# Attention and feed-forward kernel on eight cores: the order of two branches, of the first decision and of three looks

## The chip, the cores and the metric

The kernel runs on all 8 cores of one Trainium2 chip (cores 0 to 3 on one die, 4 to 7 on the other), each with its own four of the 32 batches. The metric is device time in microseconds of the slowest core, median over runs.

## The reference

For each batch, 112 latent rows of width 256 attend to 375 context rows (16 heads of 64), then comes a feed-forward block of width 1024 with ternary weights:

```python
lat, ctx = layernorm(layernorm(x), w, b), layernorm(context, w, b)
q, k, v = lat @ Wq, *split(ctx @ Wkv)            # 16 heads of 64
attn = softmax(clip(q k^T * 64**-0.5, -11, 11))
x = x + (attn v) @ Wo + bo
h = silu(ln(x) @ w1.T * s1) * (ln(x) @ w2.T * s2)
h = gelu(h @ h1.T * s);  h = gelu(h @ h2.T * s)
x = x + h @ w3.T * s3
```

w1, w2, h1, h2 and w3 hold only -1, 0 and 1.

## The kernel before

**Work.** A core does its four batches (e = 0 to 3), with a pair of heads as the unit of the attention: 32 pairs g, in eight groups of four, the steps t = 0 to 7 of every engine's program. On TensorE `group(t)` computes, in this order: the row sums (S) and the attention times V (P) of step t - 1, the scores of the step's four pairs (`qk`), then the projections V and K for later steps, the output projection W, and transposes. Each engine has its order written out by hand, and they wait for each other on semaphores. What stands in the list `USERS` gives the numbers that the waits count to.

**Banks.** The eight PSUM banks are dealt out by hand. The scores of pair g take the two banks of slot g mod 3 (`slot_bank`), so pair g waits until the exp of pair g - 3 has read its own. Units K, V, Q, S and P take turns in two banks (`RING`), so the third V product of a step waits for ScalarE's copy of the first.

**ScalarE** does in a step: looks (below), the four exps, the rounded head of the attention's output, the copies of V and K, and further looks. **VectorE** takes the reciprocal of the sums, normalises, clips the four exps, and does the layer norms. **GpSimd** adds up the exps over the chunks of keys. Values that must be precise go through TensorE as two or three rounded parts ("head" and "tail").

**Two paths.** The feed-forward weights are exact in the short float format (F32R) if their low 16 bits are zero, as those of ternary weights are. The kernel finds this out at run time. A *look* reads 1024 words' low halves of each row of a weight and accumulates them; there are 12 early looks (w1, w2, h1), done by ScalarE (`look_early`, line 993, an ACTIVATE and an ACTIVATION_READ_ACCUMULATOR each), and 10 late ones (h2, w3) by VectorE. How many early looks stand in a step ahead of its exps is `LOOKS_BEFORE`, how many behind its copies `LOOKS_BEHIND`. `look_for_low_bits(i)` reduces them, `sum_low_bits(i)` adds over the partitions with a one-column product into the bank of unit ("Z", i), `set_inexact(i)` writes the result, at most 1, to `inexact`. TensorE's sequencer then loads it into a register and branches:

```python
pe.wait_ge(inexact_set, 1)
low = pe.value_load(inexact[0:1, 0:1])
with pe.If(low < 1):
    feed_forward(exact=True)
with pe.Else():
    feed_forward(exact=False)
```

`feed_forward` holds all that TensorE does behind step 7: `last_attention_and_first_products`, then the second decision, of the same form, and `last_products` (the last hidden layer N and the output layer F). The exact path gives weights and activations to TensorE as F32R; the general path gives both as float32, which this trace shows as two MATMUL and two LDWEIGHTS rows for each product (the scores are such products). With the inputs of this case both decisions find nothing (0) and the exact path runs.

**The end.** VectorE scales and adds the four output tiles, ScalarE issues a store for each (line 1113) and waits for all four.

**Other transfers.** SyncE's queue issues the loads. When the V products of step 7 are ready it issues h2 (8 transfers of 512 KB), and when all scores are done, w3.

Of the kernel before, what the change touches and what calls it, by code (L numbers as in the profile page):

```python
# [65 lines left out]
GROUPS = E * PAIRS // GROUP  # L66
LAST_PAIRS = 2
PAIRS_OF = [list(range(GROUP * t, GROUP * (t + 1))) for t in range(GROUPS)]
FINAL = PAIRS_OF[-1][-LAST_PAIRS:]
# [1 line left out]
NORM_AT = {0: 1, 2: 2, 4: 3}  # L71
VECTOR_ROOTS = (0, 1)
ROWS_AT = {5: 0, 6: 1}
LOOKS_BEFORE = {5: 2, 7: 3}
LOOKS_BEHIND = {4: 2, 5: 3, 6: 2}
FIRST_KEYS = GROUP + 2
COPY, COPY_LANES = 512, 3
# [12 lines left out]
def keys_of(t):  # L90

    e, half = divmod(t + 1, 2)
    return [(e, GROUP * half + n) for n in range(FIRST_KEYS - GROUP if t == 0 else 0, GROUP)] if t + 1 < GROUPS else []


def queries_of(t):
    return list(range(GROUP, PAIRS)) if t == 0 else []


def values_of(t):  # L100

    e, half = divmod(t, 2)
    return [(e,) + hc for hc in (V_HIGH if half else V_LOW)] if t else []


def output_of(t):

    return [t // 2 - 1] if t and t % 2 == 0 else []
# [7 lines left out]
def rows_of(t):  # L116

    return [ROWS_AT[t]] if t in ROWS_AT else []


def users_of_group(t):

    users = [("S", t - 1), ("P", t - 1)] if t else []
    users += [("QK", g) for g in PAIRS_OF[t]]
    values = [("V",) + u for u in values_of(t)]
    if t == GROUPS - 1:
        values.insert(0, ("Z", 0))
    users += values + [("K",) + u for u in keys_of(t)] + [("Q", m) for m in queries_of(t)]
    users += [("W", e) for e in output_of(t)] + [("X", e, k) for e in turns(t) for k in range(KC)]
    return users + [("T", e) for e in rows_of(t)]  # L130

# [33 lines left out]
def slot_bank(g, n):  # L165

    return RINGS + 2 * (g % SLOTS) + n


def banks_of(user):  # L170

    if user in PROLOGUE:
        return [PROLOGUE.index(user) % 8]
    if user in RING:
        return [RING.index(user) % RINGS]
    if user[0] == "QK":
        return [slot_bank(user[1], n) for n in range(2)]
    if user[0] == "X":
        return [slot_bank(PAIRS_OF[2 * user[1] - 1][2], user[2])]
    if user == ("Z", 0):  # L180
        return [slot_bank(FINAL[0] - 1, 0)]
    if user == ("W", E - 1):
        return [slot_bank(FINAL[1] + 1, 1)]
    if user == ("T", E - 1):
        return [slot_bank(FINAL[1], 1)]
    if user == ("T", E - 2):
        return [slot_bank(FINAL[1] + 1, 0)]
    if user[0] == "W":
        return [slot_bank(PAIRS_OF[2 * user[1] + 3][0], 0)]
    if user[0] == "T":  # L190
        return [slot_bank(PAIRS_OF[user[1] + 6][0], 1)]
    return [FF_BANKS[FF_UNITS.index(user) % 8]]
# [89 lines left out]
def program(nc, io, out):  # L282
    ff_copy = nc.dram_tensor("ff_copy", [P, FF_COLS], F32, kind="Internal").ap()
    with ExitStack() as ctx:
# [175 lines left out]
        with nc.Block() as block:  # L460
# [125 lines left out]
            def _(pe):  # L586
# [119 lines left out]
                def pv(t):  # L706
                    e, half = divmod(t, 2)
                    ps = open_unit(("P", t))
                    for hc in V_HIGH if half else V_LOW:
                        wait_emptied(pe, ("V", e) + hc, "A")  # L710
                    for n, g in enumerate(SUMMED_OF[t]):
                        pe.wait_ge(clipped, g + 1)
                        for c in range(SC):
                            for h in range(2):
                                last = nc.tensor.matmul(ps[h * D:(h + 1) * D, n * NQ:(n + 1) * NQ], v[0:KEYS_IN[c], c, 2 * (g % PAIRS) + h, :],  # L715
                                                        probs[0:KEYS_IN[c], g % PROBS, h, c, :], start=c == 0, stop=c == SC - 1)
                    last.then_inc(unit_ready, 1)
# [43 lines left out]
                def sum_low_bits(i):  # L761

                    ps = open_unit(("Z", 0)) if i == 0 else open_ff(("Z", i))
                    pe.wait_ge(low_ready, i + 1)
                    nc.tensor.matmul(ps[0:1, 0:1], low_seen[:, i:i + 1], ones[:, 0:1], start=True, stop=True).then_inc(unit_ready, 1)
# [15 lines left out]
                def group(t):  # L781
                    if t:
                        sum_rows(t - 1)
                        pv(t - 1)
                    for g in PAIRS_OF[t]:
                        qk(g)
                    if t == 1:
                        pe.wait_ge(tails["VH"], 1)
                    if t == GROUPS - 1:
                        sum_low_bits(0)  # L790
                    for unit in values_of(t):
                        project_v(*unit)
                    for unit in keys_of(t):
                        if t == 0:
                            pe.wait_ge(tails["K%d" % (unit[1] // 2)], 1)
                        project_k(unit[0], (unit[1],))
                    for m in queries_of(t):
                        pe.wait_ge(wq_cuts[m // 2], 1)
                        project_q(m)
                    for e in output_of(t):  # L800
                        project_o(e)
                    for e in turns(t):
                        transpose_ctx(e)
                    for e in rows_of(t):
                        transpose_rows(e)
# [66 lines left out]
                def last_products(exact):  # L872
                    w_of, x_of = views(exact)
                    hidden("N", h2_tile, act_b, MIDDLE, w_of, x_of)
                    ps = [open_ff(("F", r)) for r in range(E)]

                    def down(r, k):
                        for i in range(2):
                            made = nc.tensor.matmul(ps[r][0:NQ, 0:DIM], x_of(act_a[i][:, k, r * NQ:(r + 1) * NQ]),  # L879
                                                    w_of(w3_tile[:, k, :]), start=k + i == 0, stop=k == HC - 1 and i == 1)  # L880
                        return made

                    for k in range(HC // 2):
                        pe.wait_ge(hidden_ready, LAST + k + 1)
                        for r in range(E):
                            down(r, k)
                    pe.wait_ge(hidden_ready, LAST + HC)
                    for r in range(E):
                        for k in range(HC // 2, HC):
                            last = down(r, k)  # L890
                        last.then_inc(unit_ready, 1)
# [27 lines left out]
                def feed_forward(exact):  # L919

                    last_attention_and_first_products(exact)
                    pe.wait_ge(inexact_set, 2)
                    pe.wait_ge(h2_in, 16 * HC)
                    pe.wait_ge(w3_in, 16)
                    late_low = pe.value_load(inexact[0:1, 1:2])
                    with pe.If(late_low < 1):
                        last_products(exact=True)
                    with pe.Else():
                        last_products(exact=False)

                pe.wait_ge(inexact_set, 1)
                low = pe.value_load(inexact[0:1, 0:1])
                with pe.If(low < 1):
                    feed_forward(exact=True)
                with pe.Else():
                    feed_forward(exact=False)

            @block.scalar
            def _(act):
# [177 lines left out]
            def _(dve):  # L1117
# [216 lines left out]
                for t in range(GROUPS):  # L1334
                    if t and rows_of(t - 1):
                        tail_rows(rows_of(t - 1)[0])
                    if t:
                        reciprocal_of_sums(t - 1)
                        norm_o(t - 1)
                        for e in turns(t - 1):  # L1340
                            split_ctx(e)
                    if t == GROUPS - 1:
                        look_for_low_bits(0)
                    for g in PAIRS_OF[t]:
                        if g == FINAL[1]:
                            set_inexact(0)
                        clip(g)
                    if t:
                        tail_of_o(t - 1)
                    if t in NORM_AT:  # L1350
                        normalise_ctx(NORM_AT[t])
                    if t == 0:
                        tail("VH")
                    if t == 1:
                        for half in range(2):
                            cut_wo(half)
                    if t + 1 in NORM_AT:
                        ctx_stats(NORM_AT[t + 1])
                    if t % 2 and t > 1:
                        normalise_rows(t // 2 - 1)  # L1360
                    for e in output_of(t):
                        finish(e)
# [104 lines left out]
```

## Time and profile before

| what | value |
|---|---|
| median of 3 runs | 232.97 us (232.52 to 233.36) |
| the profiled execution | 232.55 us, span of the slowest core 230.7 us |
| spans of the 8 cores | 228.0 to 230.7 us |
| TensorE busy | 223.3 us, 97% (2270 MATMUL, 2270 LDWEIGHTS) |
| VectorE, ScalarE, GpSimd busy | 153.6, 110.2, 58.5 us |
| mean granted TensorE clock | 0.993 to 1.000 by core |

The profile is of core 3, the slowest. Its times run from the first instruction's start. A matmul's duration is from its start to its modelled end, and overlaps the next one's; the distance of two starts is what it costs. PE is TensorE's multiply, PEld its weight load, and a q behind a name means the engine's sequencer. The time reported for a run is longer than the span by what lies before its first and behind its last instruction.

### The profile page before, as it was taken

What the parts mean: (1) busy time and instruction counts of PE and PEld (TensorE: products, weight loads), DVE (VectorE), ACT (ScalarE), POOL (GpSimd) and SP (SyncE); (2) the same over time, 40 slices, a digit from 0 to 9 for tenths busy, and PEclk for the clock granted to TensorE, in tenths of its full rate; (3) what the DMA queues carried; (4) which work ended last, traced back from release to release, by engine and by line L of the source; (5) the groups of instructions that cost most, each with busy time, mean ns of one, the idle gap of its engine ahead of it and who ended that gap; (6) DMA issues with size and microseconds to landing.
All of it is one profiled execution on the core that took longest, in us unless ns stands there. A gap on an engine that the chain in (4) does not pass through costs nothing.

```text
span 230.7 us, 5480 instructions; the slowest of 8 cores (228.0 to 230.7 us)
## 1 busy us (share of the span) xinstructions
PE 223.3 (97%) x2270; PEld 205.8 (89%) x2270; DVE 153.6 (67%) x299; ACT 110.2 (48%) x197; POOL 58.5 (25%) x106
## 2 busy tenths in 40 slices
PE   7999999999999999999999999999999999999990
PEld 7888899898899898998998997999999989999990
DVE  4898599997607979439876089957999731333242
ACT  2568686643524636488486686129651221212200
POOL 1000090398840785601809105000000000000000
PEclk9999999999999999999999999999999999999998
DMA  5999768876657877767865000899100000000002
GB/s 124 259 357 302 227 176 150 150 158 155 141 170 234 205 239 207 219 159 155 164 171 138 0 3 4 210 289 342 74 0 0 0 4 0 0 0 0 3 21 64
DMA packets 13099, 30.43 MB, mean 132 GB/s; under 512 B 1424, under 2 KB 2960, under 8 KB 12816
## 3 DMA queue, kind: packets, MB, share of 16 engines
q1 hardware_dynamic: 12416, 29.45, 48.6%
q10 hardware_dynamic: 656, 0.59, 0.9%
q8 instruction: 20, 0.33, 0.6%
q14 instruction: 7, 0.06, 0.1%
HBM read 29.58 MB, written 11.99 MB: 180 GB/s over the span
## 4 chain that ended last, share of the span: by engine, by line
PE 89%; DVE 4%; POOL 4%; issue 1%; POOLq 0%; DVEq 0%
PE banks L606 34%; PE banks L813 27%; PE banks L690 8%; PE banks L715 7%; PE banks L879 3%; PE banks L590 3%; PE banks L702 3%; POOL sums L555 2%; POOL sums L558 2%; DVE rden L1197 1%; PE banks L614 1%; PE banks L734 1%; PE banks L725 1%; PE banks L757 0%; DVE ctxT_lo L1150 0%
## 5 line engine op out<-in xcount | busy, mean ns | idle before, releaser
L555 POOL TENSOR_TENSOR sums<-probs 128x224 f32<-128x224 f32 x30 | 24.3, 809 | 72.4 <-DVE probs L1191 69.8
L1109 ACT ACTIVATE full<-banks,smalls 128x448 f32<-128x448 f32 x16 | 10.0, 635 | 39.3 <-PE banks L813 39.3
L1004 ACT ACTIVATE probs<-banks 128x672 f32<-128x672 f32 x32 | 20.9, 736 | 14.5 <-PE banks L690 14.4
L1197 DVE RECIPROCAL rden<-banks 128x448 f32<-128x448 f32 (+1 forms) x8 | 22.3, 2781 | 4.9 <-PE banks L702 4.9
L1191 DVE TENSOR_SCALAR probs<-probs 128x672 f32<-128x672 f32 x32 | 22.6, 746 | 4.1 <-ACT probs L1004 3.1
L558 POOL TENSOR_TENSOR sums<-sums,probs 119x224 f32<-119x224 f32 x30 | 23.5, 782 | 2.4
L813 PE MATMUL banks<-b_lo,h 128*128 128x448 f32 x64 | 23.4, 365 | 0.0
L813 PE MATMUL banks<-b_hi,h 128*128 128x448 f32 x64 | 23.4, 365 | 0.0
L813 PE MATMUL banks<-a_hi,ff_early 128*128 128x448 f32 x64 | 23.3, 364 | 0.0
L813 PE MATMUL banks<-a_lo,ff_early 128*128 128x448 f32 x64 | 23.2, 362 | 0.0
L957 ACT COPY keys<-banks 128x375 f32<-128x375 f32 x32 | 15.1, 474 | 15.6 <-PE banks L606 15.5
L690 PE MATMUL banks<-q_full,keys 64*64 64x112 f32 x768 | 21.3, 260 | 0.0
L961 ACT COPY v<-banks 128x512 f32<-128x512 f32 x24 | 14.1, 588 | 13.8 <-PE banks L606 13.8
L690 PEld LDWEIGHTS banks<-q_full,keys 64*64 64x64 f32 x768 | 18.9, 133 | 2.0 <-issue 0.6
L606 PE MATMUL banks<-ctxT_hi,wkv_hi 128*128 128x376 f32 x60 | 20.4, 339 | 0.0
L606 PE MATMUL banks<-ctxT_lo,wkv_hi 128*128 128x376 f32 x60 | 20.1, 335 | 0.0
L606 PE MATMUL banks<-ctxT_hi,wkv_lo 128*128 128x376 f32 x60 | 20.1, 335 | 0.0
L606 PE MATMUL banks<-wkv_hi,ctxT_hi 128*128 128x512 f32 x48 | 19.5, 407 | 0.0
L606 PE MATMUL banks<-wkv_lo,ctxT_hi 128*128 128x512 f32 x48 | 18.8, 391 | 0.0
L715 PE MATMUL banks<-probs,v 128*64 128x112 f32 x360 | 18.7, 259 | 0.0
L606 PE MATMUL banks<-wkv_hi,ctxT_lo 128*128 128x512 f32 x48 | 18.7, 390 | 0.0
L715 PEld LDWEIGHTS banks<-probs,v 128*64 128x64 f32 x360 | 17.7, 136 | 0.0
(166 smaller groups left out, 483.4 us busy)
## 6 DMA issues: line engine op xcount, KB each, us to landing
ff_copy<-in_ff_dram SPq DMA_DIRECT2D x44, 256.0 KB, 5.0
ff_early<-ff_copy SPq DMA_DIRECT2D x12, 512.0 KB, 4.6
h<-ff_copy SPq DMA_DIRECT2D x8, 512.0 KB, 10.1
ctx_in<-in_ctx_dram SPq DMA_DIRECT2D x3, 384.0 KB, 14.0
raw_q<-in_wq_dram SPq DMA_DIRECT2D x4, 256.0 KB, 9.4
raw_o<-in_wo_dram SPq DMA_DIRECT2D x1, 1024.0 KB, 14.1
w<-ff_copy SPq DMA_DIRECT2D x1, 1024.0 KB, 15.6
raw_kv_K<-in_wkv_K_dram SPq DMA_DIRECT2D x3, 256.0 KB, 9.3
```

Of the source, the lines that this page charges most:

```text
L555: nc.gpsimd.tensor_tensor(total, p[:, :, 0, :], p[:, :, 1, :], ALU.add).then_inc(half_summed, 1)
L558: nc.gpsimd.tensor_tensor(total[some], total[some], p[some, :, 2, :], ALU.add).then_inc(chunks_summed, 1)
L606: last = nc.tensor.matmul(out, a, b, start=start and n == 0, stop=stop and n == len(passes) - 1)
L690: last = nc.tensor.matmul(banks[first:first + HALF, slot_bank(g, h), c * NQ:(c + 1) * NQ], keys[rows, m, c * SP_ + first:c * SP_ + first + ...
L715: last = nc.tensor.matmul(ps[h * D:(h + 1) * D, n * NQ:(n + 1) * NQ], v[0:KEYS_IN[c], c, 2 * (g % PAIRS) + h, :], probs[0:KEYS_IN[c], g % ...
L813: made = nc.tensor.matmul(ps[:, cols], w_of(w[:, k, m * P:(m + 1) * P]), x_of(part[i][:, k, cols]), start=first and i == 0, stop=last and ...
L957: nc.scalar.copy(keys[:, m, 0:SK], bank(("K", e, m))[:, 0:SK]).then_inc(act_emptied, 1)
L961: nc.scalar.copy(v[:, c, 8 * half:8 * half + 8, :], bank(("V", e, half, c))[0:SP_, :].rearrange("p (h d) -> p h d", d=D)).then_inc(act_emp ...
L1004: nc.scalar.activation(probs[:, g % PROBS].rearrange("p h c n -> p h (c n)"), banks[0:SP_, first:first + 2, 0:SC * NQ], ACT.Exp).then_inc( ...
L1109: nc.scalar.activation(full[:, m % 2, :], bank((name, m))[:, 0:ROWS], ACT.Gelu, scale=s[:, m:m + 1]).then_inc(act_emptied, 1)
L1191: nc.vector.tensor_scalar(p, p, float(np.exp(-CLIP)), float(np.exp(CLIP)), ALU.max, ALU.min).then_inc(clipped, 1)
L1197: nc.vector.reciprocal(rden[:, cols], bank(("S", t))[:, cols]).then_inc(rden_ready, 1)
```

## The change

1. The branches are turned round: the general path stands first (`If(low > 0)`), the exact path in the `Else`, at both decisions.
2. In the last step (t = 7) the first decision's parts move. On TensorE the one-column product Z goes from behind the four pairs' scores to ahead of them, and its result from a bank of pair 29's slot to one of pair 30's. On VectorE the reduction goes ahead of the reciprocal, and `set_inexact(0)` from before the last clip to right behind the reciprocal.
3. Three of ScalarE's looks move from ahead of the exps of step 7 to ahead of those of step 6.

```diff
-LOOKS_BEFORE = {5: 2, 7: 3}
+LOOKS_BEFORE = {5: 2, 6: 3}
 LOOKS_BEHIND = {4: 2, 5: 3, 6: 2}
...
     users = [("S", t - 1), ("P", t - 1)] if t else []
+    if t == GROUPS - 1:
+        users.append(("Z", 0))
     users += [("QK", g) for g in PAIRS_OF[t]]
...
     if user == ("Z", 0):
-        return [slot_bank(FINAL[0] - 1, 0)]
+        return [slot_bank(FINAL[0], 1)]
...
                         pv(t - 1)
+                    if t == GROUPS - 1:
+                        sum_low_bits(0)
                     for g in PAIRS_OF[t]:
                         qk(g)
                     if t == 1:
                         pe.wait_ge(tails["VH"], 1)
-                    if t == GROUPS - 1:
-                        sum_low_bits(0)
...
-                    with pe.If(late_low < 1):
+                    with pe.If(late_low > 0):
+                        last_products(exact=False)
+                    with pe.Else():
                         last_products(exact=True)
-                    with pe.Else():
-                        last_products(exact=False)
...
-                with pe.If(low < 1):
+                with pe.If(low > 0):
+                    feed_forward(exact=False)
+                with pe.Else():
                     feed_forward(exact=True)
-                with pe.Else():
-                    feed_forward(exact=False)
...
+                    if t == GROUPS - 1:
+                        look_for_low_bits(0)
                     if t:
                         reciprocal_of_sums(t - 1)
+                        if t == GROUPS - 1:
+                            set_inexact(0)
                         norm_o(t - 1)
                         for e in turns(t - 1):
                             split_ctx(e)
-                    if t == GROUPS - 1:
-                        look_for_low_bits(0)
                     for g in PAIRS_OF[t]:
-                        if g == FINAL[1]:
-                            set_inexact(0)
                         clip(g)
```

## Rows read from the trace of the kernel before

**Rows 1.** The page, core 3: instruction queue; chain's share by engine.
```profile
q8 instruction: 20, 0.33, 0.6%
...
PE 89%; DVE 4%; POOL 4%; issue 1%; POOLq 0%; DVEq 0%
```
**Rows 2.** Timeline of ScalarE, steps 6 and 7: start, duration, what [idle before].
```profile
117.58 1.06 ACT L993 ACTIVATE seen<-ff_early 128x1024 bf16<-128x1024 uint16 x1
...
118.76 1.06 ACT L993 ACTIVATE seen<-ff_early 128x1024 bf16<-128x1024 uint16 x1
...
120.05 2.60 ACT L1004 ACTIVATE probs<-banks 128x672 f32<-128x672 f32 x4
...
136.87 0.19 ACT L993 ACTIVATION_READ_ACCUMULATOR seen<-ff_early 128x1 f32 x1
137.37 2.60 ACT L1004 ACTIVATE probs<-banks 128x672 f32<-128x672 f32 x4 [0.32 <-PE banks L690]
...
140.79 0.59 ACT L961 COPY v<-banks 128x512 f32<-128x512 f32 x1 [0.37 <-PE banks L606]
```
**Rows 3.** Instructions of line 447 (waits for a bank) in 120.75 to 120.95.
```profile
L447 PEldq EVENT_SEMAPHORE  x1: 51/51/51, 120.8 to 120.8; - x1
```
**Rows 4.** The chain in order of time: start, us, what.
```profile
119.17 2.56 PE banks L690 x96
...
136.49 2.56 PE banks L690 x96
...
217.76 7.54 PE banks L879 x64
```
**Rows 5.** Timeline of VectorE, step 7.
```profile
134.22 2.96 DVE L1197 RECIPROCAL rden<-banks 128x448 f32<-128x448 f32 x1 [0.16 <-PE banks L702]
137.27 0.62 DVE L1206 TENSOR_TENSOR oT<-banks,rden 128x448 f32<-128x448 f32 x1
```
**Rows 6.** TensorE's sequencer by line: ns min/median/max, first and last start.
```profile
L932 PEldq TENSOR_LOAD <-inexact x1: 495/495/495, 141.4 to 141.4; - x1
...
L933 PEldq COMPARE_BRANCH  x1: 95/95/95, 142.0 to 142.0; - x1
...
L926 PEldq COMPARE_BRANCH  x2: 65/1776/3486, 188.6 to 223.0; - x2
```
**Rows 7.** Timeline of TensorE behind the two decisions.
```profile
143.42 0.32 PE L702 MATMUL banks<-sums,ones 128*64 128x112 f32 x2
...
191.65 0.37 PE L813 MATMUL banks<-b_hi,h 128*128 128x448 f32 x1
```
**Rows 8.** Windows: length, busy (count) by engine, clock, DMA share, GB/s.
```profile
142.00:188.55 46.55, 46.41 (x322) 43.32 (x321) 37.32 (x76) 17.96 (x32) 0.07 (x1) 1.00 0.38 114
188.55:223.00 34.45, 34.45 (x192) 32.33 (x191) 10.53 (x21) 6.25 (x10) 0.00 (x0) 1.00 0.00 1
190.00:215.59 25.59, 25.59 (x129) 23.72 (x128) 7.79 (x16) 4.97 (x8) 0.00 (x0) 1.00 0.00 1
```
**Rows 9.** DMA queues in 189 to 191: packets, MB, share of 16 engines.
```profile
q8 instruction: 1, 0.02, 3.1%
```
**Rows 10.** Stores' us to landing, min/median/max: core 3's last, core 6's last two.
```profile
DMA to landing us min/median/max: 4.0/4.0/4.0
...
DMA to landing us min/median/max: 2.0/2.1/2.2
```
**Rows 11.** DMA queues of core 3 in 227.8 to 230.
```profile
q8 instruction: 1, 0.02, 2.6%
q10 hardware_dynamic: 8, 0.01, 2.2%
```
**Rows 12.** Windows: core 0; core 3; line 590 (warm-ups) on core 3, its columns PE, PEld.
```profile
227.60:229.20 1.60, 0.00 (x0) 0.00 (x0) 0.00 (x0) 0.00 (x0) 0.00 (x0) 0.50 0.09 24
...
227.60:229.20 1.60, 0.00 (x0) 0.00 (x0) 0.00 (x0) 0.00 (x0) 0.00 (x0) 1.00 0.06 15
...
2.00:5.00 3.00, 3.00 (x16) 3.00 (x16) 1.00 0.85 206
```

More of the change, by code:

```diff
@@ L123, in users_of_group @@
     users = [("S", t - 1), ("P", t - 1)] if t else []
+    if t == GROUPS - 1:
+        users.append(("Z", 0))
     users += [("QK", g) for g in PAIRS_OF[t]]
-    values = [("V",) + u for u in values_of(t)]
-    if t == GROUPS - 1:
-        values.insert(0, ("Z", 0))
-    users += values + [("K",) + u for u in keys_of(t)] + [("Q", m) for m in queries_of(t)]
+    users += [("V",) + u for u in values_of(t)] + [("K",) + u for u in keys_of(t)] + [("Q", m) for m in queries_of(t)]
     users += [("W", e) for e in output_of(t)] + [("X", e, k) for e in turns(t) for k in range(KC)]
@@ L1341, in _ @@
                             split_ctx(e)
-                    if t == GROUPS - 1:
-                        look_for_low_bits(0)
                     for g in PAIRS_OF[t]:
-                        if g == FINAL[1]:
-                            set_inexact(0)
                         clip(g)
```

## The prediction, made before the changed kernel had run

> **What bounds the kernel now.** I read the page's totals and its chain first: TensorE is busy 97% of the span and carries 89% of the chain [rows 1]. So a time saved or lost elsewhere counts only where TensorE stands still for it, or behind its last product. Then came the timeline of ScalarE at the two places where the three looks leave and arrive [rows 2], TensorE's own wait there [rows 3, 4], the rows of TensorE's sequencer at both decisions [rows 6, 7], and the end of the span, where only the stores are left [rows 10, 11].
>
> **Three looks, a step sooner.** In step 7 the looks end at 137.06 (136.87 + 0.19) and the first exp starts at 137.37, when its scores come [rows 2]: there they fill time in which ScalarE waits anyway, and taking them away gives nothing. In step 6 there is no such time. The looks that stand there already end at 119.9, and the exps start at 120.05 [rows 2]. Three more, at the pitch of 1.18 between 117.58 and 118.76, are 3.55 us straight ahead of the exps. Who waits: the score banks are three slots, so the fourth pair of the step (27) takes the slot of the first (24). TensorE's wait for it ended at 120.8, when the first exp ended (120.05 + 0.74), and the engine came to pair 27 at 119.17 + 3 x 0.64 = 121.09 [rows 3, 4]. The cover is thus 0.2 to 0.3 us. With the first exp 3.55 us later, TensorE stops before pair 27 for that less 0.25, and with 0.1 of restart **3.4 us** (bounds 3.1 and 3.6). Everything else of TensorE is queued behind it, so the loss is not given back. VectorE's clips and GpSimd's sums slide by the same and have room: the sums are wanted a whole projection phase later.
>
> **First decision ahead of the last scores.** Its work stays the same: a one-column product, a reduction, a minimum and a memset change places. On VectorE they now stand around the reciprocal (134.22, 2.96 us long), ahead of the normalisation at 137.27 [rows 5]. The product's bank is now one of pair 30's, whose wait ends with the minimum at about 137.4; TensorE reaches pair 30 at 136.49 + 0.12 + 2 x 0.64 = 137.9 [rows 4]. Price 0, bounds 0 and 0.4 if the minimum is late. And it brings nothing: the sequencer loads the flag at 141.4 [rows 6], right behind ScalarE's first copy of V (140.79 + 0.59 = 141.38 [rows 2]), which frees the bank of the third V product. The load stands behind that product in both kernels, so an earlier flag waits longer and no more.
>
> **General path first.** The weights are ternary, so both decisions go to the exact path. Now it stands right behind the branch, and the branches cost 95 and 65 ns. But line 926 has a second row, at 223.0: the jump over the general path. It took 3,486 ns [rows 6]. The instruction queue brought 20 packets in 0.33 MB, 16 KB each [rows 1], one for some 256 instructions (129 products and 128 loads between two of them [rows 8]). I read the jump's time as the wait for the packet with its target. In the changed kernel both exact paths are reached by such a jump, and the one at the end is gone.
>
> Jump 1 would hold the sequencer to 142.0 + 3.49 = 145.5; the engine now starts the next sums at 143.42 [rows 6, 7]. 145.5 + 0.1 - 143.4 = **2.2 us**. Jump 2 would run from 188.6 to 192.05, and the engine runs out where the last hidden layer starts, 191.65 [rows 6, 7]. With 0.1 of restart **0.5 us**. Bounds of both: nothing, if the targets are there already, and 0.2 more each.
>
> The Trainium skill ("Advanced Engine Details and Errata", Control Flow Timing) gives about 108 ns for a compare-and-branch. The rows agree where the branch falls through and not where it jumps; with 108 ns both terms would be 0 and the sum 2.7 us less.
>
> The end: the last store took 4.0 us from issue to landing on this core; on core 6 the last two took 2.0 and 2.2 [rows 10]. From 227.8 on the DMA queues show one instruction packet and eight small ones of the stores [rows 11]. I read it as the block behind the target of the end jump, which holds one DMA engine while that engine's share of the last store waits. Without the end jump nothing is fetched there, and the landing should be that of core 6, 4.0 - 2.0 = **-2.0 us** (bounds 0 and -2.3).
>
> Sum so far: 3.4 + 0 + 2.2 + 0.5 - 2.0 = +4.1.
>
> **What the stalls bring with them.** (a) The clock. TensorE's last product ends at 217.76 + 7.54 = 225.3 [rows 4]. In 227.6 to 229.2 the granted clock is 0.50 on core 0 and still 1.00 on core 3 [rows 12]: some cores fall to the lower level (1.2 GHz) after little more than 2 us of rest, some not before 4. A stop of 3.4 us lies between, and the time is that of the slowest of eight cores, so I count one fall. At the start the lower level can be seen in the warm-ups, one in 188 ns (16 in 3.00 us, in 2 to 5 [rows 12]), so it lasts some 4 us; half of 3.8 us is lost, **1.9** (bounds 0 and 4, with a second fall behind jump 1). (b) The block behind the target. The path between the decisions is 322 products and 321 loads and the 28 or so that are queued, 671 in all; the last layers are 192 and 191 and three waits, 387 [rows 8]. On the general path each feed-forward product is two. Between the decisions those are 4 x 23 of the gates and 128 of the hidden layer, so 440 instructions more, and 384 more in the last layers. Target 1 then lies about 671 + 440 + 771 + 387 = 2,270 instructions behind its branch. With blocks of 256, and a boundary a few instructions behind decision 2 (a packet in 189 to 191 [rows 9]), this is some 60 into a block and 200 ahead of its end; target 2 is about 35 ahead of one. 200 instructions last 5.8 us there. The next block would be asked for at 145.5, when the late weights fill the DMA engines, and in that stage I expect it twice as late as the target itself, 7.6 us: **1.8 us** (bounds 0 and 3.1). Behind jump 2, 35 instructions last 3.5 us and the DMA engines are idle: 0 (up to 1.3).
>
> Total: 4.1 + 1.9 + 1.8 = +7.8. The profiled execution took 232.55 (its span of 230.7 and 1.9 around it), the median is 232.97, 0.4 above. Added to the median: **240.8 us**.
>
> **Rivals.** *Bare terms* (no fall of the clock, next block in time): 232.97 + 4.1 = 237.1, from 236.2 to 238.6. For it: core 3's clock outlasted a longer rest, and the count of blocks assumes that nothing pads the code. *Cheap jumps* (targets loaded already): 3.4 - 2.0, with or without the 1.9 of the clock: 234.4 to 236.3. Against it: 3,486 ns for a jump over 771 instructions, and target 1 is three times as far. *Scores' wait hidden*: 2.7 - 2.0, and up to 3.7 behind jump 1: 233.7 to 237.4; against it, a wait that ended with the very exp that is moved [rows 3]. *All at its dearest*: over 243.5. *The other side*: the instruction packet at the end is what counts, -2.0: 231.0. It decides once the stalls ahead of it are under 1.3 together; by the rows they are 6.1, so the scores' wait and most of jump 1 would both have to vanish. *No change*: the end just pays for what is left of them.
>
> **How the numbers follow.** Forecast (the four terms with one or both companions, 238.6 to 243.5): 0.50. Bare terms 0.24. Cheap jumps 0.07. Scores' wait hidden 0.06. Over 243.5: 0.04. The end alone 0.05. No change 0.04. The range 235.8 to 243.5 holds the first two and half of the next two, 0.8; within the forecast alone it is 238.6 to 243.5. A measurement of this kernel tells 0.3% (0.7 us) from nothing. Faster 0.05, same 0.04, slower 0.91.
>
> **What would show it.** Six looks in a row ahead of the exps of step 6, and a gap of 3 us or more on TensorE before the last pair of that step; two branches of some 3.5 us and none at the end; a gap of 2 us ahead of the last sums and of 0.5 ahead of the last hidden layer; a granted clock of 0.50 behind a gap on some cores; a gap of 1 to 3 us within the output projection of the last batch; last stores that land 2.1 us behind their issue. I am wrong if the branches stay under 0.2 us, if pair 27 does not wait, or if the stores land as late as now.

## The result and the profile after

The changed kernel takes **242.49 us** (median of four runs, 239.96 to 243.22) against 232.97 for the kernel before, run on the same chip: ratio 1.0375, with a 95% interval of 1.0342 to 1.0408. By the medians it is 9.5 us slower, by that ratio 8.7; forecast were 7.8, within a range that reached to 10.5. Runs in which one whole die shows a lower clock than the other, or that lie over 1.5% above the fastest of their kernel, are left out of this comparison and of the ratios that follow.

The first view is the list of cores (span, mean granted clock). The time is that of the slowest.

```profile
core 2: 237.0 us, clock 0.993
core 3: 240.4 us, clock 0.977
core 4: 237.4 us, clock 0.986
core 5: 239.2 us, clock 0.986
...
```

In the kernel before, the cores were within 2.7 us and the medians of the two dies were 230.3 and 230.5. Now those medians are 237.6 and 237.9, which is +7.3 and +7.4. Core 3 is another 2.8 behind, and it has the lowest clock. That already says that two things have to be explained: what every core pays, and what the slowest one pays more.

**Six looks in a row.** The timeline of ScalarE, step 6 (start, duration, what, [idle before]), answers to [rows 2]:

```profile
122.35 1.06 ACT L992 ACTIVATE seen<-ff_early 128x1024 bf16<-128x1024 uint16 x1
123.32 0.19 ACT L992 ACTIVATION_READ_ACCUMULATOR seen<-ff_early 128x1 f32 x1
123.41 1.95 ACT L1003 ACTIVATE probs<-banks 128x672 f32<-128x672 f32 x3
```

Six looks stand in a row from 116.44 to 123.51, and the first exp starts at 123.41; it was at 120.05. TensorE's timeline in the same stretch and at both decisions:

```profile
119.15 1.96 PE L689 MATMUL banks<-q_full,keys 64*64 64x112 f32 x72
124.27 1.40 PE L689 MATMUL banks<-q_full,keys 64*64 64x112 f32 x24 [3.16 <-ACT probs L1003]
...
149.21 0.39 PE L605 MATMUL banks<-wkv_hi,ctxT_lo 128*128 128x512 f32 x1
153.24 0.60 PE L701 MATMUL banks<-sums,ones 128*64 128x112 f32 x8 [3.64 <-issue]
...
202.85 0.36 PE L812 MATMUL banks<-a_lo,ff_early 128*128 128x448 f32 x1
203.50 0.44 PE L812 MATMUL banks<-b_hi,h 128*128 128x448 f32 x1 [0.29 <-issue]
```

Pair 27 waits 3.16 us for the exp of the first pair of its step, and its own 24 products then take 1.40 us; the same 24 take 0.81 us where the clock stayed up (core 6 in the first experiment below). Ahead of the sums and ahead of the last hidden layer the engine waits for "issue", that is for no semaphore: its sequencer had nothing to give it. The sequencer's own rows, by line, answer to [rows 6]:

```profile
L931 PEldq TENSOR_LOAD <-inexact x1: 500/500/500, 147.6 to 147.6; - x1
...
L932 PEldq COMPARE_BRANCH  x1: 4945/4945/4945, 148.1 to 148.1; - x1
...
L925 PEldq COMPARE_BRANCH  x1: 3379/3379/3379, 200.0 to 200.0; - x1
```

Two branches are long now and there is none at the end. On the other seven cores the first took 3,405 to 4,005 ns; the second took 3,275 to 3,879 over all cores. On every core the first one ends 1.4 to 1.6 us behind the end of the first instruction packet that starts after it, on core 3 too, where that packet came late: this bears out the reading that the jump waits for it. The stores at the end (answer to [rows 10]), and VectorE at the moved decision (answer to [rows 5]):

```profile
L1112 ACTq DMA_DIRECT2D out_dram<-x_n x4: 323/323/346, 235.4 to 238.2; - x4
...
DMA to landing us min/median/max: 1.8/1.8/1.8
```
```profile
140.34 2.96 DVE L1196 RECIPROCAL rden<-banks 128x448 f32<-128x448 f32 x1
...
143.38 0.06 DVE L1294 MEMSET idle<- 1x1 f32 x1
143.47 0.62 DVE L1205 TENSOR_TENSOR oT<-banks,rden 128x448 f32<-128x448 f32 x1
```

The flag is ready at 143.44 and is loaded at 147.6, so 4.2 us of its earliness are spent waiting. The load still stands right behind ScalarE's first copy of V (147.50, against the 147.6 of the load). No store lands late. The *tail*, from the end of VectorE's last instruction to the end of the span, is 2.25 to 2.31 us on all eight cores; in the kernel before it was 3.9 to 4.5 on seven of them and 2.4 on core 6.

**Where the 9.7 us of core 3's span went.** The chain in order of time (start, us, what) lets the two kernels be compared piece by piece. First pieces of the kernel before that were not shown, then the same pieces after:

```profile
121.73 11.33 PE banks L606 x66
...
139.17 4.32 PE banks L606 x18
...
145.18 1.16 PE banks L715 x24
...
147.84 2.89 PE banks L606 x24
...
154.30 30.78 PE banks L813 x168
```
```profile
125.67 13.52 PE banks L605 x66
...
145.29 4.32 PE banks L605 x18
...
155.59 2.22 PE banks L714 x24
...
159.31 2.82 PE banks L605 x24
...
165.70 30.78 PE banks L812 x168
```

| point on core 3 | before | after | shift | what was added since the point above |
|---|---|---|---|---|
| scores of pair 27 start | 121.09 | 124.27 | 3.18 | wait for the exps |
| projections of step 6 end | 133.06 | 139.19 | 6.13 | 2.95: slower products |
| V of step 7 starts | 139.17 | 145.29 | 6.12 | 0: the moved decision |
| first sums behind decision 1 | 143.42 | 153.24 | 9.82 | 3.70: jump 1 |
| output projection starts | 147.84 | 159.31 | 11.47 | 1.65: slower products |
| the long piece of the feed-forward (168 products) starts | 154.30 | 165.70 | 11.40 | about 0 |
| last hidden layer starts | 191.65 | 203.50 | 11.85 | 0.45: jump 2 |
| last product ends | 225.30 | 237.21 | 11.91 | 0.06 |
| end of the span | 230.7 | 240.4 | 9.7 | -2.2: the end |

The slower products are the clock. Windows of core 3 (length, busy and count of PE, PEld, DVE, ACT, POOL, then the granted clock):

```profile
123.50:130.30 6.80, 6.04 (x35) 4.82 (x36) 4.28 (x5) 3.63 (x7) 5.32 (x7) 0.50 0.27 78
...
154.20:157.70 3.50, 3.50 (x43) 3.50 (x41) 2.66 (x3) 0.00 (x0) 0.00 (x0) 0.51 1.00 323
```

Core 3 worked at the lower level (1.2 GHz) for 6.8 us behind the first stop and for another 3.4 behind the second. The same 24 products of line 714 took 2.22 us there and 1.16 in the kernel before. On six of the other seven cores the clock fell behind the first stop too (3.4 us long on four, 6.8 on two); it fell behind the second on cores 2 and 6.

One companion that was forecast shows itself on other cores only. Core 1, TensorE's timeline at the end of the output projection:

```profile
157.97 0.28 PE L605 MATMUL banks<-wo_hi,oT_lo 128*112 128x256 f32 x1
159.77 0.42 PE L812 MATMUL banks<-f_hi,ff_early 128*128 128x336 f32 x1 [1.52 <-issue]
```

Again the engine waits for "issue", 1.80 us from start to start; cores 0 and 7 have 1.01 there. None of the cores whose clock had fallen behind the second stop (2, 3, 6) has it, and cores 4 and 5 have neither. What tells them apart is the next instruction packet: where there is a gap, the products go on 1.3 to 1.6 us behind that packet's end (158.46 on core 1), and on the other five cores the packet had ended 1.5 to 4.6 us before the engine came to the place.

### The profile page after: what moved, and what is told of

It is laid out like the page before. It is cut to its first block, busy times and chain, and to the rows that moved or that the text cites. A ratio compares the mean times of both kernels' runs of the same rounds, so it can differ in the third digit from the quotient of the medians.

```text
span 240.4 us, 5479 instructions; the slowest of 8 cores (237.0 to 240.4 us)
## 1 busy us (share of the span) xinstructions
PE 228.2 (95%) x2270; PEld 209.5 (87%) x2270; DVE 154.0 (64%) x299; ACT 110.6 (46%) x197; POOL 58.4 (24%) x106
## 4 chain that ended last, share of the span: by engine, by line
PE 87%; DVE 5%; ACT 4%; issue 2%; POOL 0%; ACTq 0%; POOLq 0%; DVEq 0%
PE banks L605 35%; PE banks L812 26%; PE banks L689 8%; PE banks L714 7%; PE banks L878 3%; PE banks L589 3%; PE banks L701 3%; ACT seen L992 2%; PE banks L613 1%; DVE wkv_lo L1299 1%; PE banks L724 1%; DVE x_n L1183 1%; DVE x_stats L1171 1%; PE banks L733 0%; DVE ctxT_lo L1165 0%
## 5 line engine op out<-in xcount | busy, mean ns | idle before, releaser
L689 PE MATMUL banks<-q_full,keys 64*64 64x112 f32 x768 | 22.0, 264 | 3.2 <-ACT probs L1003 3.2
L605 PE MATMUL banks<-wkv_hi,ctxT_hi 128*128 128x512 f32 x48 | 20.5, 428 | 0.0
L714 PE MATMUL banks<-probs,v 128*64 128x112 f32 x360 | 19.9, 268 | 0.0
L605 PE MATMUL banks<-wkv_lo,ctxT_hi 128*128 128x512 f32 x48 | 19.7, 410 | 0.0
L605 PE MATMUL banks<-wkv_hi,ctxT_lo 128*128 128x512 f32 x48 | 19.4, 405 | 0.0
L714 PEld LDWEIGHTS banks<-probs,v 128*64 128x64 f32 x360 | 18.9, 142 | 0.0
```

What stands on the lines that cost most here:

```text
L605: last = nc.tensor.matmul(out, a, b, start=start and n == 0, stop=stop and n == len(passes) - 1)
L689: last = nc.tensor.matmul(banks[first:first + HALF, slot_bank(g, h), c * NQ:(c + 1) * NQ], keys[rows, m, c * SP_ + first:c * SP_ + first + ...
```

## The experiments

**Only the looks.**

```diff
-LOOKS_BEFORE = {5: 2, 7: 3}
+LOOKS_BEFORE = {5: 2, 6: 3}
```

> The kernel before with only the three looks moved ahead of the exps of step 6. Theory (the first exp gates the fourth pair's scores, and the stop brings the clock down on some cores): a gap of 3.1 to 3.4 us on TensorE before pair 27, a granted clock of 0.50 behind it on several cores, no gain anywhere: 232.97 + 3.3 + 1.7 to 3.4 = 238.0 to 239.7. Rival 1 (the stop costs its own length and the fallen clock is hidden behind other engines): 236.3. Rival 2 (the looks are hidden and the whole loss of the changed kernel comes from its branches): 233.0.

238.2 us against 233.04, ratio 1.0221 (1.0201 to 1.0242): +5.2. On every core pair 27 starts 3.42 us behind the product before it. Core 1 and core 6:

```profile
124.14 1.40 PE L690 MATMUL banks<-q_full,keys 64*64 64x112 f32 x24 [3.16 <-ACT probs L1004]
```
```profile
123.70 0.81 PE L690 MATMUL banks<-q_full,keys 64*64 64x112 f32 x24 [3.16 <-ACT probs L1004]
...
123.50:126.80 3.30, 3.10 (x34) 2.60 (x35) 3.09 (x4) 2.96 (x6) 2.46 (x4) 1.00 0.18 56
```

The same stop, to a hundredth, and only one of the two clocks falls: core 6 keeps 1.00 and ends at 232.4 us, core 1 is at 0.50 for 6.8 us and ends at 236.5. In this profile the clock fell on five of eight cores (6.8 us on three, 3.4 on two). The stop alone is thus worth about 3 us and the clock the rest, and the rest is what the slowest core has. The end jump is still there, with its late landing: six of the eight tails are 3.5 to 4.6 us.

**One and two looks instead of three.**

```diff
-LOOKS_BEFORE = {5: 2, 7: 3}
+LOOKS_BEFORE = {5: 2, 6: 1, 7: 2}
```

> The kernel before with one of the three looks moved to step 6 and two left in step 7. Theory: the cover of 0.25 us is gone and the rest of one look is lost, 1.18 - 0.25 + 0.1 = 1.0 us, and a stop this short leaves the clock up on all cores: 234.0. If a short stop brings the clock down too: 235.5 or more. If one look is hidden: 233.0. Together with the run that moves all three, this tells the part that goes with the length of the stop from the part that comes with the clock.

233.71 against 233.04 (eight runs), ratio 1.0025 (1.0007 to 1.0043): +0.7, with no fall of the clock.

```profile
122.10 0.81 PE L690 MATMUL banks<-q_full,keys 64*64 64x112 f32 x24 [0.80 <-ACT probs L1004]
```

A look is 1.18 us, the stop 0.80: about 0.4 of each first look was covered, where the prediction read a cover of 0.2 to 0.3. With two looks:

```diff
-LOOKS_BEFORE = {5: 2, 7: 3}
+LOOKS_BEFORE = {5: 2, 6: 2, 7: 1}
```

> The kernel before with two of the three looks moved to step 6. Theory (length of the stop, and from some 2 us on a fallen clock on part of the cores): a gap of 2.2 to 2.3 us before pair 27, 233.0 + 2.1 = 235.1 if all clocks stay up, and since the gaps of 2.4 to 2.9 us at the first decision brought it down on four of eight cores, more likely a granted clock of 0.50 on some cores here too: 236.5 to 237. Rival (a fallen clock needs the whole 3.4 us): 235.1, mean granted clock 0.99 or more on all cores.

Three runs of 237.47 to 240.17; ratio 1.0168 with a wide interval, 1.0037 to 1.03, as this chip was less steady (its runs of the kernel before go from 233.1 to 236.5). The slowest core, core 1:

```profile
124.97 1.08 PE L690 MATMUL banks<-q_full,keys 64*64 64x112 f32 x24 [1.98 <-ACT probs L1004]
```

A stop of 2.0 us, and the clock fell for 3.4 us on five of the eight cores. Core 1 has a stop of 1.77 us at 108.4 besides, which this edit did not make: there the two looks ahead of the exps of step 5 end late, as they do on single cores of other runs. So the price of two looks is known only loosely. Stops of 0.8, 2.0 and 3.2 us thus cost 0.7, some 4 (loosely) and 5.2: not a straight line.

**Only the branches** turned round, both decisions and looks where they were.

```diff
-                    with pe.If(late_low < 1):
-                        last_products(exact=True)
-                    with pe.Else():
+                    with pe.If(late_low > 0):
                         last_products(exact=False)
+                    with pe.Else():
+                        last_products(exact=True)
...
-                with pe.If(low < 1):
-                    feed_forward(exact=True)
-                with pe.Else():
+                with pe.If(low > 0):
                     feed_forward(exact=False)
+                with pe.Else():
+                    feed_forward(exact=True)
```

> The kernel before with only the two branches turned round (looks and first decision as before). Theory: jump 1 of 3.3 to 4 us, of which 2.2 to 2.7 stand open, jump 2 open by 0.5 to 1.1, and the stores land 2.1 us behind their issue instead of 4.0: 232.97 + 2.5 + 0.7 - 2.1 = 234.1; with the block behind target 1 late by 1 to 1.8 us, or the clock down on one core, 235.1 to 236.0. Rival (the gain at the end is not the branches' doing, the landing stays at 4.0): 236.2 to 238. Rival 2 (jumps hidden): 231 to 233.

235.6 against 233.04, ratio 1.0124 (1.0088 to 1.0159): +2.6. Both jumps are there and all tails are 2.25 to 2.31. Its core 3, then its core 5, TensorE's timeline behind decision 1, each with the sequencer's row of the branch:

```profile
146.16 0.60 PE L702 MATMUL banks<-sums,ones 128*64 128x112 f32 x8 [2.49 <-issue]
154.78 0.42 PE L813 MATMUL banks<-f_hi,ff_early 128*128 128x336 f32 x1 [1.40 <-issue]
...
L933 PEldq COMPARE_BRANCH  x1: 3815/3815/3815, 142.2 to 142.2; - x1
```
```profile
146.11 1.01 PE L702 MATMUL banks<-sums,ones 128*64 128x112 f32 x8 [2.33 <-issue]
...
L933 PEldq COMPARE_BRANCH  x1: 3656/3656/3656, 142.3 to 142.3; - x1
...
146.00:149.50 3.50, 3.39 (x37) 3.42 (x39) 2.34 (x3) 0.00 (x0) 0.00 (x0) 0.51 0.98 255
```

Core 3 kept its clock and has the second gap. Core 5 fell to 0.51, did 37 products where core 3 did 70 in the same stretch, and had no second gap: it came to the end of the block later, when the next one was there. Three cores (1, 3, 4) show the gap alone, four (0, 2, 5, 6) the low clock alone, core 7 neither, none both. The prediction added the two companions; behind the same jump none of the 24 cores of three kernels (the changed one, this one, and the first branch alone) has both.

**One branch at a time.** Second decision only (the first half of that diff):

> The kernel before with only the second branch turned round. Theory: a jump of 3.3 to 3.8 us at the second decision, of which 0.5 to 0.9 stand open on TensorE, no gain at the end (the exact path still ends with a jump over the general one of the first branch, so instruction packets still meet the last store, tail as before, 3.9 to 4.5 us behind VectorE's last instruction on most cores): 233.04 + 0.7 = 233.7. If the count of instructions is right to 20, this jump also lands just ahead of a block's end, and a second gap of 1 to 3 us follows within 40 instructions: 234.5 to 236. Rival (the branches' order at the second decision is what frees the end): tail of 2.3, 231.6.

Two runs, 235.44 and 234.51, against 232.5 to 233.5 for the kernel before; too few for an interval. Core 1, TensorE's sequencer at the branch, and the engine:

```profile
L926 PEldq COMPARE_BRANCH  x1: 3473/3473/3473, 188.5 to 188.5; - x1
...
192.26 0.44 PE L813 MATMUL banks<-b_hi,h 128*128 128x448 f32 x1 [0.45 <-issue]
195.62 0.47 PE L813 MATMUL banks<-b_hi,h 128*128 128x448 f32 x1 [1.06 <-issue]
```

Here jump 2 brings two gaps: its own, 0.6 to 1.1 us from start to start over the cores, and 2.8 to 3.4 us later one of 0.9 to 1.4 us, where the block behind the target's is late. The end keeps its jump, as that one leaves the first decision's exact path, and tails of 3.8 to 5.0 us on seven cores. With both branches turned there is no such second gap: the code between has moved, and with it, by the count, the place of the target in its block (argued, not tested).

First decision only (the second half):

> The kernel before with only the first branch turned round. Theory: jump of 3.3 to 4 us at the first decision, 2.3 to 2.7 of it open, then the block behind the target late by 1 to 1.7 us at the end of the output projection on the cores whose clock stays up, or a fallen clock on the others; the end still has a jump (over the general last layers, 771 instructions) with its packets, tail as before: 233.04 + 2.5 + 1.5 = 237.0 (236 to 238). Rival (a far target is no dearer than none, all of it is hidden): 233.0.

238.01, 235.75 and 236.44, ratio 1.0133 (1.007 to 1.0196). The first branch takes 3.4 to 3.9 us, the second 80 ns, and the jump at the end 3.2 to 3.9 again, with tails of 2.3 to 6.1 us.

**Only the early decision**, moved as in the change on both engines, with the exact path first and the three looks given to VectorE (behind its other work of step 6), so that they stand ahead of no exp.

```diff
-LOOKS_BEFORE = {5: 2, 7: 3}
+LOOKS_BEFORE = {5: 2}
+VECTOR_LOOKS = 3
...
+                    if t == GROUPS - 1:
+                        look_for_low_bits(0)
                     if t:
                         reciprocal_of_sums(t - 1)
+                        if t == GROUPS - 1:
+                            set_inexact(0)
...
+                    if t == 6:
+                        for n in range(EARLY_LOOKS - VECTOR_LOOKS, EARLY_LOOKS):
+                            look(n, early[:, n * LOOK:(n + 1) * LOOK])
```

> The changed kernel's move of the first decision ahead of the last scores, with the exact path first in both branches as before, and with the three looks given to VectorE in step 6, where it waits 7.9 us for the output projection. Theory: the loads of the flags and the branches stay where they are, TensorE has no gap, 233.0 (232.5 to 233.5). Rival (the product's new bank makes TensorE wait for VectorE's minimum ahead of pair 30): a gap there and 233.4 to 234. Rival 2 (the early decision is worth something by itself): under 232.3.

Ratio 1.0003 (0.9972 to 1.0035). VectorE and the sequencer on core 5:

```profile
137.59 0.08 DVE L1294 TENSOR_SCALAR inexact<-banks 1x1 int32<-1x1 f32 x1
...
L932 PEldq TENSOR_LOAD <-inexact x1: 499/499/499, 141.9 to 141.9; - x1
```

The flag is ready 4.1 us ahead of its load; it is neither gain nor loss.

**No branches at all.** The general path and both branches are left out, and `feed_forward(exact=True)` and `last_products(exact=True)` are called straight; the flags are still worked out and loaded. This is a bound, and no kernel for other weights.

```diff
-                    with pe.If(late_low < 1):
-                        last_products(exact=True)
-                    with pe.Else():
-                        last_products(exact=False)
+                    last_products(exact=True)
```

and the same for the first branch.

> The kernel before without its general path: both branches and the general feed-forward code are left out, the exact path follows straight on, looks and decision values are still computed. Theory (the end jump's instruction packets hold back the last store on one DMA engine): no instruction packet after 222 us, last landing 2.0 to 2.2 us behind the issue instead of 4.0, 232.97 - 2.1 = 230.9, the two branches themselves being worth 0.1 at most. Rival (the late landing belongs to the fourth store as such, or to the end of the program): 232.9, landing still near 4.0.

230.9, ratio 0.991 (0.9885 to 0.9935): -2.1. All eight tails are 2.25 to 2.31 us, the stores as in the changed kernel, and no instruction packet comes behind 217:

```profile
L1107 ACTq DMA_DIRECT2D out_dram<-x_n x4: 323/323/347, 224.3 to 227.0; - x4
...
DMA to landing us min/median/max: 1.8/1.8/1.8
```

So nearly all that the two branches cost in the kernel before is the last store, held up by the fetch behind the end jump. The packets of the kernel before show how: on core 3 the instruction packet starts at 228.18 and takes 0.90, and the last eight packets of the store stand between 229.07 and 229.8. On all seven cores with the late landing the last eight start within 0.02 us of the instruction packet's end. On core 6, where the packet ran from 227.16 to 228.46, none of the store's waits for it.

**Can the end be had without the jumps ahead?** The jump stays at the end, and TensorE's program comes to it later: it waits for two of VectorE's four output tiles.

```diff
                 def last_products(exact):
...
+                    if exact:
+                        pe.wait_ge(summed, 2)
```

> The kernel before, and TensorE waits for two of the four output tiles (VectorE's second sum, about 224.3) before it jumps over the general path at its end. Theory (what costs is that the packet of the block behind the jump's target falls among the last store's transfers): the jump starts 1.3 us later, its first packet meets only the earlier stores, its second comes at 228.7 or later, when all has landed; tail of 2.3 to 2.5 on most cores, 231.0 (230.8 to 231.6). Rival (the end jump costs by its length, or the packets count and not their time): 233.0 or more, up to 234.3.

231.5, ratio 0.9961 (0.9931 to 0.999): the fastest version that keeps both paths. On the slowest core, core 5, the jump starts at 224.8 (223.0 in [rows 6]) and the last stores land within 3.2 us:

```profile
L928 PEldq COMPARE_BRANCH  x2: 65/2086/4106, 189.0 to 224.8; - x2
```
```profile
L1115 ACTq DMA_DIRECT2D out_dram<-x_n x4: 322/334/1109, 223.9 to 226.7; - x4
...
DMA to landing us min/median/max: 1.8/2.5/3.2
```

The jump runs to 228.9, the last store lands at 229.3 and the span ends at 229.7. So the stores still end the span, and TensorE is only 0.4 us ahead of them. A repetition on the less steady chip:

> The same kernel as in the run with the wait for two tiles, to tell its gain better. Theory: 231.4 to 231.7, a ratio of 0.993 to 0.996 to the kernel before, and still 0.5 us above the kernel without a general path, since TensorE comes out of the jump 4 us later. Rival (the earlier result was chance): 233.0.

Ratio 0.9947 (0.9889 to 1.0005), the same within its interval. Waiting for all four tiles:

```diff
+                    if exact:
+                        pe.wait_ge(summed, 4)
```

> The kernel before, and TensorE waits for all four output tiles (226.2) before it jumps over the general path at its end. Theory (it is the packet's place among the transfers): now the jump's first packet, at about 227.1, falls among the last store's transfers and holds up its share on one DMA engine, and TensorE itself comes to the end only at 226.2 + 3.5 and what follows; 232.5 to 233.5, so the gain of the wait for two tiles is gone. Rival (any wait ahead of the jump helps, since it keeps the sequencer from fetching early): 231.5.

Ratio 1.0048 (0.9994 to 1.0102). The jump starts at 226.1 or later, takes 3.85 to 4.1 us, and all tails are 4.2 to 4.5 us. This is too late twice over: TensorE comes out of the jump at 230.0 or later, and the jump's packet meets the last store again, which lands in 3.5 to 3.9 us.

**The changed kernel with a longer lead for jump 1.** Looks on VectorE, and the third V product of step 7 behind the decision in both paths, so that the load of the flag no longer waits for the copy of V.

```diff
-                    for unit in values_of(t):
+                    for unit in values_of(t)[:2 if t == GROUPS - 1 else None]:
...
+                    project_v(*values_of(GROUPS - 1)[2])
```

> The changed kernel with its two costs attacked: the three looks are VectorE's in step 6, and the third V product of step 7 stands behind the first decision, inside both paths, so that the flag's load no longer waits for ScalarE's copy of V. Theory: no gap in step 6; the load comes at about 138.9 instead of 141.4, the jump ends at 143.1, the engine runs out at 141.9, so 1.2 to 1.5 us stay open (2.5 to 2.9 before); then 0.6 to 1.1 at the second decision and the gain of 2.1 at the end: 233.0 + 1.3 + 0.8 - 2.1 = 233.0, up to 234.5 with the block behind the target late. Rival (the load is held by the queue and comes no sooner): 235.6, as with the branches alone.

Ratio 1.0074 (1.0007 to 1.0141). The early flag is used now: the branch starts at 139.35 to 140.5. But it takes 4.0 to 4.9 us. The packet of the code in sequence is fetched just before the target's or into it, and the target's takes 1.5 to 2.1 us where it took 0.9 to 1.4. The gap, 1.7 to 2.5 us, is only some 0.5 us shorter than the 2.4 to 2.9 of the kernel with the branches alone, so the 233.0 that was expected, no loss, was missed.

## Why the prediction was right, and which sizes were off

Direction and mechanisms were as written; the time was under-forecast by 1.7 us, and two of the terms did not meet on the slowest core as the sum had them. That the total came as near is in part luck: on core 3 the clock cost 2.7 us more than forecast and jump 1 cost 1.5 more, and the 1.8 of (b) was not there. By its steps:

- **Looks, +3.4.** Measured 3.2 on TensorE (3.16 idle), on all eight cores with the looks alone and on seven in the changed kernel; on core 5, which an earlier stop of 0.7 us had set back, it was 2.9. The cover was 0.4 instead of 0.25.
- **Early decision, 0.** Right: 0 on core 3 between the projections and V, and 1.0003 by itself. The reason given, a load that stands behind the copy of V, is seen in both kernels.
- **Jump 1, +2.2.** Too small. The engine's loss, gap less the usual 0.32 between the last V product and the sums, is 2.2 to 2.8 us on seven cores (2.1 to 2.6 with the branches alone) and 3.7 on core 3. The jump itself is 3.4 to 4.0 us rather than the single 3,486 ns of [rows 6], and once 4.9. On core 3 the packet with the target came 2.2 us after the branch began and on the others 0.9 to 1.6; why is open. The upper bound of +0.2 rested on one row of one jump, made while the DMA engines were otherwise idle.
- **Jump 2, +0.5.** Measured 0.45 on core 3, 0.13 to 0.95 over all cores.
- **The end, -2.0.** Measured -2.2: shown from three sides, with no jump at the end (changed kernel and branches alone), with no branch at all, and with the jump kept and delayed. With no fetch beside it the store lands in 1.8, not in the 2.0 of core 6.
- **(a) The clock, +1.9.** This is the term that was mis-sized most. Its 3.8 us at the lower level rest on no row shown ([rows 12] give the pitch of the warm-ups for 3.0 us, not when the level changed); measured were 3.4 or 6.8. For the looks alone the sum held, +5.2 measured and 3.4 + 1.9 forecast, though there too the slowest core was down for 6.8 us. In the whole change core 3 paid 2.95 behind the first stop, where the low clock lasted 6.8 us and not 3.8, and 1.65 behind jump 1: 4.6 together. The text had a second fall as its upper bound, 4, but counted one because "the time is that of the slowest of eight cores"; by that same reason it should have counted more. Which core falls differs at an identical stop, so the more stops there are, the likelier it should be that one of the eight has them all. The four runs agree with that in part: in the fastest, 239.96, no core is under a mean clock of 0.986, and in the other three the slowest has 0.977 to 0.979. But it is core 3 all three times, which chance alone hardly explains.
- **(b) The block behind target 1, +1.8.** It is there, as a gap of 1.0 to 1.8 us from start to start, but on three cores only and not on the slowest. Its size was worked out with a slip: twice the 3.49 us of the jump is 7.0 and not 7.6, which makes 1.2 instead of 1.8. The count put the end of the block 200 instructions behind the target; the gap stands between the output projection and the first product behind it, some 219 instructions behind. The count was good; adding (b) to the clock's fall was not, since a core whose clock fell comes late enough to find the block. On cores 4 and 5 the packet came early enough without that.

Core 3's own terms are 3.18 + 2.95 + 3.70 + 1.65 + 0.45 + 0.06 - 2.2 = +9.8 (the shifts give 9.7). The looks alone and the branches alone make 5.2 + 2.6 = 7.8, and the whole change 9.5; as ratios 1.0221 x 1.0124 = 1.035, still within the interval of 1.0375. So an interaction of the parts is likely from core 3's two low stretches (10.2 us together), but the timed runs alone do not prove one.

The Trainium skill ("Runtime: NRT & Kernel Launch", Instruction fetch mechanics) says that a taken branch whose target is not in the current window forces a fetch of the target's page before execution can go on. Every run here agrees: 3.2 to 4.9 us where the branch jumps, 65 to 95 ns where it falls through, with one 16 KB packet about 1 us behind the start of most jumps. The 108 ns that the Trainium skill ("Advanced Engine Details and Errata", Control Flow Timing) gives for a compare-and-branch would have made both jumps free; here only the branch that falls through comes near them, with its 65 to 95 ns.

Open: why the same stop lowers the clock on one core and not on another, why it is core 3 that falls twice in three of four runs, and why its packet was late.

## What to carry to other kernels

Put the path that is taken right behind its branch when the engine has little queued ahead of it; a jump costs the sequencer 3 to 5 us here wherever it stands, so let it stand where the engine has that much work queued, or behind its last work but clear of the last stores. Before moving work ahead of something on a filled engine, read what waits for it: 3.5 us of looks that were free in one step cost 5.2 us in the step before (the looks alone). On eight cores, price each stop of TensorE of some 2 or 3 us with a fall of the clock on the slowest core, and expect several stops to meet on one of them.

## What the runs showed of the hardware that was not expected

- A stop of TensorE of 2.0 us was enough for the granted clock to fall to 0.50 on five of eight cores, one of 3.2 us left three of eight at 1.00, and one of 0.8 us lowered none. Where it fell it stayed down for 3.4 or for 6.8 us.
- A jump can cost twice: once for the block of its target, and again (0.9 to 1.8 us from start to start) where the engine runs out of that block before the next one is there.
- A fetch of instructions for TensorE delays a transfer of another queue: the last store's 4.0 us of [rows 10] against 1.8, with only the stores themselves beside it. The store's last eight packets start where the one of 16 KB ends.
- Giving up 1.8 us at the end of TensorE's program (the wait for two tiles) made the kernel 0.4% faster, and giving up about 3 made it no faster.
